# Joining the last three expert blocks to their tokens by products, and a first-layer product ahead of the gate

### Which function is being tuned?

```python
probs = softmax(xf @ gate_w + gate_b)                   # 1024 tokens of a core, 8 experts
gates, expert_idx = top_k(probs, 2)
h = relu(einsum('nc,ech->neh', xf, w1) + b1)             # 256 -> 512
expert_out = einsum('neh,ehc->nec', h, w2) + b2          # 512 -> 256
weights = einsum('nk,nke->ne', gates, one_hot(expert_idx))
out = einsum('ne,nec->nc', weights, expert_out)
x = layernorm(x + out)
```

### What does the change do?

- The last three blocks (20 to 22, `JOINED = 3`) are no longer scattered to HBM. For each, VectorE builds a matrix of 128 rows by 1,024 tokens that holds the row's gate weight in its token's column, and TensorE multiplies it with the block's results, for eight tiles of tokens, into four accumulating PSUM banks.
- `expert_shares` is filled with zeros beforehand, by two DMAs in the first pass, and loaded when block 19 has been scattered. VectorE adds the shares of groups 0 and 1 after block 20 and those of groups 2 and 3 after block 22. TensorE adds the sums of groups 0 and 1 to the banks by an identity product; for groups 2 and 3 VectorE adds the bank to the sum.
- The gate's weights go to HBM in a table of one per place, and GpSimd gathers those of the three blocks' rows after it has scattered block 17.
- The first layer's weights of a block have three buffers in place of two. Their copies for blocks 1 and 2 move behind the last element's normalisation. The product of block 0 moves ahead of the gate's products, that of block 1 to where block 0's was, and two warming rounds are run in place of five.
- The results' PSUM shrinks from two banks to the halves of one, and a block's result now waits for VectorE to have read the one before.

The diff, cut to its core:

```diff
+                shared.fill_shares(sp, i)
...
+    WB = 3
...
-        self.w1_of_block = over_outputs.tensor("w1_of_block", [P, 2, KT, HID])
-        self.hT = over_outputs.tensor("hT", [P, 2, HT, P])
+        self.w1_of_block = over_outputs.tensor("w1_of_block", [P, self.WB, KT, HID])
...
-    shares = nc.dram_tensor("expert_shares", (PLACES, D), F32, kind="Internal").ap()
+    shares = shared.shares
+    row_weights = nc.dram_tensor("row_weights", (PLACES, 1), F32, kind="Internal").ap()
+    JOINED = 3
+    SCATTERED = BLOCKS - JOINED
+    SUMMED = 2
...
+        columns = weights.over_heads.tensor("columns", [P, TOKENS])
+        assert KT * weights.w1_of_block.shape[3] == TOKENS
+        select = [weights.over_heads.tensor("select0", [P, TOKENS]),
+                  w1_of_block[:, SCATTERED % weights.WB].rearrange("p k n -> p (k n)")]
...
-        hps = psum("hps"); yps = psum("yps"); xps = psum("xps", 1); route = psum("route", 1)
-        last_element["bank"] = route[:, 0]
+        place_f = sb("place_f", [P, JOINED, 1]); beyond = sb("beyond", [P, JOINED, 1]); token = sb("token", [P, JOINED, 1])
+        row_weight = sb("row_weight", [P, JOINED])
+
+        hps = psum("hps"); yps = psum("yps", 1); joined0 = psum("joined0", 1); xps = psum("xps", 1); joined1 = psum("joined1", 3)
+        yps = yps[:].rearrange("p a (b d) -> p (a b) d", d=D)
+        last_element["bank"] = joined1[:, 0]
+        joined_bank = lambda g: joined0[:, 0] if g == 0 else joined1[:, g - 1]
+        joined_tile = lambda t: joined_bank(t // GT)[:, t % GT * D:t % GT * D + D]
...
-        used = [len(range(n, BLOCKS, YB)) for n in range(YB)]
+        used = [len(range(n, SCATTERED, YB)) for n in range(YB)]
...
+            sp.wait_ge(weights_made, 1)
+            with nc.allow_non_contiguous_dma(reason="one weight per row, once"):
+                for k in range(TOP):
+                    sp.dma_start(row_weights[k * TOKENS:(k + 1) * TOKENS, :].rearrange("(t p) a -> p (t a)", p=P),
+                                 router.weight[:, k, :]).then_inc(table_stored, 16)
...
-            for b in range(3, BLOCKS):
+            def gather_weights():
+
+                nc.gpsimd.memset(row_weight[:], 0.0).then_inc(row_weight_made, 1)
+                pool.wait_ge(row_weight_made, 1)
+                pool.wait_ge(table_stored, 16 * TOP)
+                for j in range(JOINED):
+                    b = SCATTERED + j
+                    pool.wait_ge(xb_loaded[b % XB], 16 * (b // XB + 1))
+                    nc.gpsimd.indirect_dma_start(row_weight[:, j:j + 1], None, row_weights,
+                                                 bass.IndirectOffsetOnAxis(xb[:, b % XB, D:D + 1].bitcast(I32), 0),
+                                                 bounds_check=PLACES - 1, oob_is_err=False).then_inc(weights_loaded, 16)
+
+            for b in range(3, SCATTERED):
                 scatter(b)
                 gather(b + XB - 2)
+                if b == XB:
+                    nc.gpsimd.iota(columns[:], pattern=[[1, TOKENS]], base=0, channel_multiplier=0,
+                                   allow_small_or_imprecise_dtypes=True).then_inc(columns_made, 1)
+                if b == SCATTERED - JOINED:
+                    gather_weights()
...
-                if b >= 2:
-                    pe.wait_ge(y_made, b - 1)
+                if b >= 1:
+                    pe.wait_ge(y_made, b)
                 if b == 0:
                     for n in range(2, 4):
                         pe.wait_ge(weights.loaded[n], 16 * weights.together)
-                to = yps[:, b % 2, 0:D]
+                to = yps[:, b % 2]
...
+            def join(j, summed=False):
+
+                b = SCATTERED + j
+                pe.wait_ge(y_made, b + 1)
+                pe.wait_ge(select_made, j + 1)
+                for t in range(TT):
+                    mm = multiply(nc, joined_tile(t), select[j % 2][:, t * P:t * P + P], y_sb[:, b % YB], j == 0, True)
+                    if j == JOINED - 1 and t % GT == GT - 1:
+                        mm.then_inc(joined_ps, 1)
+                if j < JOINED - 1:
+                    mm.then_inc(joined, 1)
+
+            def add_own(g):
+
+                pe.wait_ge(sums, (g + 1) * TOP * GT)
+                for t in range(TT)[group(g)]:
+                    multiply(nc, joined_tile(t), ident[:], at(t), False, True)
+
...
-                    if b + 1 < BLOCKS and b + 1 != EARLY:
+                    if 0 < b < BLOCKS - 1 and b + 1 != EARLY:
                         hidden(b + 1)
+                    if SCATTERED < b - 1:
+                        join(b - 2 - SCATTERED)
                     results(b, expert[b])
...
-            for _ in range(5):
+            for _ in range(2):
                 nc.tensor.matmul(last_element["bank"], ident[:], flat(last_element["filler"]), start=True, stop=True, skip_group_check=True)
             fetch(0)
             fetch(1)
+            hidden(0)
             last_element["pe_g"]()
             last_element["pe_l"]()
-            hidden(0)
+            hidden(1)
             last_element["pe_r"]()
             run(0, BLOCKS - 1)
+            join(JOINED - 2)
+            for g in range(SUMMED):
+                add_own(g)
+            join(JOINED - 1)
...
             last_element["act_g"]()
+            rectify(0)
             last_element["act_exponentials"]()
-            rectify(0)
             run(0, BLOCKS - 1)
...
-                    nc.scalar.activation(at(t), at(t), ACT.Identity, bias=shift[:, t:t + 1],
+                    nc.scalar.activation(at(t), joined_tile(t) if g < SUMMED else at(t), ACT.Identity, bias=shift[:, t:t + 1],
...
-                if b >= 2:
-                    ve.wait_ge(h_ps, b - 1)
-                dve.tensor_copy(w1_of_block[:, b % 2].rearrange("p k n -> p (k n)"),
+                if b >= WB:
+                    ve.wait_ge(h_ps, b - WB + 1)
+                dve.tensor_copy(w1_of_block[:, b % WB].rearrange("p k n -> p (k n)"),
                                 W1[:, bass.ds(expert[b], 1)].rearrange("p a k n -> p (a k n)")).then_inc(w_copied, 1)
...
-            copy_weights(0)
-            last_element["add_residual"]()
-            last_element["early_weights"]()
-            copy_weights(1)
-            last_element["normalise"]()
-            last_element["logits"]()
-            last_element["choice"]()
-            last_element["blocks"]()
-            copy_weights(2)
-            last_element["slots"]()
-
-            mark, total = last_element["mark"], last_element["sum"]
-            last_element["order_rest"]()
-            run(0, BLOCKS - 1, {1: [lambda: mark(1)], 2: [lambda: total(1)], EARLY: [lambda: mark(2)], EARLY + 1: [lambda: total(2)],
-                            EARLY + 3: [lambda: mark(3)], EARLY + 4: [lambda: total(3)], EARLY + 6: [last_element["weights"]]})
...
+            def locate():
+
+                for j in range(JOINED):
+                    b = SCATTERED + j
+                    ve.wait_ge(xb_loaded[b % XB], 16 * (b // XB + 1))
+                dve.tensor_copy(place_f[:], xb[:, slot_of:slot_of + JOINED, D:D + 1].bitcast(I32)).then_inc(token_chain, 1)
+                ve.wait_ge(token_chain, 1)
+                dve.tensor_scalar(beyond[:], place_f[:], float(TOKENS), -float(TOKENS), ALU.is_ge, ALU.mult).then_inc(token_chain, 1)
+                ve.wait_ge(token_chain, 2)
+                dve.tensor_tensor(token[:], beyond[:], place_f[:], ALU.add).then_inc(token_chain, 1)
+                ve.wait_ge(columns_made, 1)
+                ve.wait_ge(weights_loaded, 16 * JOINED)
+                ve.wait_ge(token_chain, 3)
+
+            def choose(j):
+
+                if j >= 2:
+                    ve.wait_ge(joined, j - 1)
+                if j == 1:
+                    ve.wait_ge(h_ps, SCATTERED + 1)
+                dve.tensor_scalar(select[j % 2][:], columns[:], token[:, j], row_weight[:, j:j + 1], ALU.is_equal, ALU.mult).then_inc(select_made, 1)
+
+            def note_weights():
+
+                last_element["weights"]()
+                ve.sem_inc(weights_made, 1)
+
+            copy_weights(0)
+            last_element["add_residual"]()
+            last_element["early_weights"]()
+            last_element["normalise"]()
+            copy_weights(1)
+            copy_weights(2)
+            last_element["logits"]()
+            last_element["choice"]()
+            last_element["blocks"]()
+            last_element["slots"]()
+
+            mark, total = last_element["mark"], last_element["sum"]
+            last_element["order_rest"]()
+            run(0, BLOCKS - 1, {1: [lambda: mark(1)], 2: [lambda: total(1)], EARLY: [lambda: mark(2)], EARLY + 1: [lambda: total(2)],
+                            EARLY + 3: [lambda: mark(3)], EARLY + 4: [lambda: total(3)], EARLY + 6: [note_weights],
+                            SCATTERED - 1: [locate, lambda: choose(0)],
```

(54 more changed lines are left out.)

### What does the profiler show before the change?

How to read it: one execution, slowest core, us unless ns; L and a number is a source line. 1 busy time by engine, 2 the same in 40 slices (tenths; PEclk the granted TensorE clock), 3 DMA queues, 4 the chain that set the end, 5 groups by cost and what they waited for, 6 DMA issues and landing times.

```text
span 458.0 us, 9576 instructions; the slowest of 8 cores (445.3 to 458.0 us)
## 1 busy us (share of the span) xinstructions
PE 383.0 (84%) x3356; PEld 310.5 (68%) x3356; DVE 297.5 (65%) x794; ACT 209.0 (46%) x587; POOL 161.7 (35%) x271
## 2 busy tenths in 40 slices
PE   5798979898989999999999999868598398999700
PEld 4475656666876788688877877546487397999600
DVE  0999796977477864877968796984474054332154
ACT  3433443444469864766566665630132223343103
POOL 4100201010026433333563245635427436653302
PEclk9999999998999999999999999999699799999955
DMA  6992152523004702030211029494202202521062
GB/s 139 275 300 108 50 164 92 163 92 93 1 2 110 173 13 93 0 93 3 93 47 48 1 91 293 124 245 150 58 24 84 73 16 76 159 69 45 2 183 92
DMA packets 34926, 45.07 MB, mean 98 GB/s; under 512 B 7389, under 2 KB 29152, under 8 KB 33984
## 3 DMA queue, kind: packets, MB, share of 16 engines
q1 hardware_dynamic: 31904, 37.09, 28.0%
q0 software_dynamic: 2976, 7.38, 5.1%
HBM read 30.79 MB, written 14.58 MB: 99 GB/s over the span
## 4 chain that ended last, share of the span: by engine, by line
PE 53%; DVE 21%; issue 7%; ACT 6%; DMA 4%; POOL 3%; another core or an unknown queue 3%; DVEq 1%; ACTq 0%; POOLq 0%; SPq 0%
PE g_ps L68 8%; PE e_yps L68 6%; PE e_hps L68 6%; PE c_score L1356 4%; PE c_ring L1370 4%; PE c_ring L61 4%; PE c_ring L1386 3%; PE c_ring L63 3%; PE c_ring L62 3%; PE g_grp L446 3%; DVE c_top L1593 2%; ACT g_diagonal L618 2%; DVE c_PT L1588 1%; DVE e_acc L2337 1%
## 5 line engine op out<-in xcount | busy, mean ns | idle before, releaser
L1273 POOL TENSOR_SCALAR c_E<-c_E,c_recip 128x256 f32<-128x256 f32 x128 | 60.3, 490 | 78.7 <-DVE c_recip L1599 78.7
L1529 ACT ACTIVATE c_E<-c_score,c_bias 128x256 f32<-128x256 f32 x128 | 58.9, 482 | 2.6 <-DVE c_bias L1595 2.6
L68 PE MATMUL e_yps<-e_w,e_hT 128*128 x184 | 45.2, 391 | 7.0 <-ACT e_hT L2247 7.0
L68 PE MATMUL e_hps<-e_xbT,e_w_of_block 128*128 128x128 f32 x368 | 47.0, 283 | 1.9 <-DVE e_w_of_block L2292 1.9
L2247 ACT ACTIVATE e_hT<-e_hps,e_b_cols 128x128 f32<-128x128 f32 x92 | 26.2, 367 | 47.2 <-PE e_hps L68 32.1
L68 PEld LDWEIGHTS e_hps<-e_xbT,e_w_of_block 128*128 128x128 f32 x368 | 44.9, 198 | 2.7 <-issue 2.5
L68 PEld LDWEIGHTS e_yps<-e_w,e_hT 128*128 128x128 f32 x184 | 34.3, 196 | 11.2 <-issue 7.2
L1593 DVE TENSOR_REDUCE c_top<-c_score 128x4 f32<-128x1024 f32 x32 | 39.0, 1218 | 4.0 <-PE c_score L1356 3.9
L1370 PE MATMUL c_ring<-s_ident,c_E 128*128 128x128 f32 x256 | 36.2, 279 | 6.3 <-POOL c_E L1273 3.4
L1370 PEld LDWEIGHTS c_ring<-s_ident,c_E 128*128 128x128 f32 x256 | 27.8, 142 | 15.5 <-issue 8.7
L2112 POOL DMA_INDIRECT expert_shares<-e_y_sb,e_xb x23 | 25.8, 1120 | 33.4 <-DVE e_y_sb L2303 29.7
(11 more groups left out here) (264 smaller groups left out, 977.5 us busy)
## 6 DMA issues: line engine op xcount, KB each, us to landing
e_w<-in_L_ffn_w_dram SPq DMA_DIRECT2D x16, 512.0 KB, 8.1
cross_values<-g_staged SPq DMA_DIRECT2D x3, 1024.0 KB, 4.0
dispatched_rows<-s_unfilled SPq DMA_DIRECT2D x1, 3036.0 KB, 19.6
c_V<-cross_values SPq DMA_DIRECT2D x2, 1024.0 KB, 6.4
e_share<-expert_shares SPq DMA_DIRECT2D x8, 256.0 KB, 5.2
g_x_in<-in_x_dram SPq DMA_DIRECT2D x4, 256.0 KB, 8.1
g_contexts<-in_ctx_dram SPq DMA_DIRECT2D x4, 256.0 KB, 9.4
c_w_values<-in_L_xattn_w_kv_dram SPq DMA_DIRECT2D x2, 512.0 KB, 10.0
```

The source lines that it names most:

```text
L68: return nc.tensor.matmul(out, w, m, start=first, stop=last, skip_group_check=True)
L1273: ins = nc.gpsimd.tensor_scalar(e, e, recip[:, p % 4, j, tt:tt + 1], 1.0, ALU.mult, ALU.mult)
L1529: ins = nc.scalar.activation(E[:, p % 4, j, tt, :], score[:, 2 * (p % 2) + j, tt, :], ACT.Exp, bias=bias[:, p % 4, j, tt:tt + 1], scale=SCALE,
```

### How fast was the old version?

| | before |
|---|---|
| median of 3 runs | 462.79 us (461.33 to 466.03) |
| the profiled execution: time, span of its slowest core | 459.76 us, 458.0 us |
| spans of the eight cores | 445.3 to 458.0 us |
| busy, share of the span: TensorE, VectorE, ScalarE, GpSimd | 84%, 65%, 46%, 35% |
| the chain that ended last: TensorE, VectorE, issue, ScalarE, DMA, GpSimd | 53%, 21%, 7%, 6%, 4%, 3% |

### What was expected?

It took VectorE to bound the stretch from gate to late blocks, then TensorE, then a scatter, a load and VectorE at the end. Gate 3.0 us and end 0.3 us off 462.8 gave 459.5 us, range 454.5 to 465.0.

### What happened to the run time?

The kernel now needs 4.2% more time.

| | before | changed |
|---|---|---|
| time, median of 4 runs each | 462.06 us (458.20 to 466.03) | 480.61 us (476.44 to 483.76) |
| profiled execution: time, span of its slowest core | 459.76, 458.0 us | 483.76, 481.8 us |
| spans of the eight cores, profiled execution | 445.3 to 458.0 us | 456.2 to 481.8 us |

The ratio to the kernel before is 1.042 (95% interval 1.023 to 1.061): slower, where 459.5 us and a gain were forecast.

What follows compares the result with a forecast made beforehand.

Steps and rivals of the forecast that it cites:

- the gate's stretch gives 3 us: Last element's gate: two weight copies, about 1.5 us each, move into VectorE's wait for logits; late blocks start about 3 us earlier.
- the end gives 0.3 us: Behind the last blocks: additions and statistics of the last two groups end near 451.1 us instead of 451.4, gaining 0.3 us.
- The wait: Ahead of the last block: VectorE reads block 21 near 435.5 us rather than 430.2, so TensorE waits over 2 us.
- the products behind the wait: TensorE's products after block 21's read: 1.7 + 3.5 + 1.7 + 3.5 us, ending near 446.3 us.
- TensorE might fall to half clock in that wait: Last 10 us of products lengthen by 7 us or more, to 466.5 us; slower by over 1% had chance 0.16.
- a wait of 8.6 us on an unknown queue: Near 355 us in the kernel: assumed to stay as it is, 8.6 us.

### Why was the prediction wrong?

The main cause of the loss is the table of gate weights. The change writes 2,048 single floats to neighbouring words of HBM, by two DMAs of 1,024 pieces of 4 bytes each, to let GpSimd look up the weights of the joined blocks' rows. The DMAs that run beside them, above all the gathers that bring the next blocks' rows, then land after 17 to 29 us instead of about 3, and TensorE stands still. With this store alone added to the kernel before, cores 0 to 3 took 458.6 us instead of 445.7 us, 2.9% longer. With the pieces made 32 bytes wide, cores 0 to 3 of the changed kernel took 444.6 and 445.7 us on two chips, 1.1 and 1.2 us under the kernel before on the same chips, where they had taken 463.1 us with the pieces of 4 bytes. The whole kernel, 1.042 of the kernel before with those, came back to level with it (460.5 and 461.0 us against 457.1 to 462.0 us on the second chip).

The step of the prediction that failed is a term that it put at nothing without a reason, the store of the table: its sum was "462.8 - 3.0 - 0.3 = 459.5 us", and the store and look-up of the table are not in it. The table is 8 KB beside the 45 MB that the kernel moves. A view that could have warned is the count of packets: a source that strides through partitions with 4-byte destinations makes one packet of each word, 2,048 of them, against 7,389 under 512 B in the whole kernel before. Their number alone does not make the loss either: the same 2,048 pieces, each to its own 512 bytes of HBM, left cores 0 to 3 at 445.6 us. A store that nobody waits for is still on the path when it slows the transfers that somebody waits for.

The other steps, one by one:

- That the gate's stretch gives 3 us, as two copies of weights leave the path between the gate's steps: right in size. The whole front part in the kernel before (three weight buffers, both copies and two products moved, fewer warming rounds) took cores 0 to 3 from 445.7 to 442.7 us. The share of the two copies in that was not shown apart.
- That the end gives 0.3 us: mis-sized. From the read of block 19 to the last variance the change took 30.1 us where the kernel before took 28.5 us, so it lost 1.6 us. The wait was as forecast: VectorE sums two groups of shares before it reads block 21, and TensorE waits, 3.7 us on the slowest core of the changed kernel (1.8 to 4.3 us over the eight). The mis-sized term is the products behind the wait, which the sum priced at full clock: the last block's result and the joining products and additions behind it took 12.3 us on six cores of the changed kernel (10.6 and 13.6 us on the other two), and 10.5 us on every core once the wait was gone. That is 1.8 us of the 1.9 us by which the end was missed.
- That TensorE might fall to half clock in that wait and stretch the last products by 7 us or more, the forecast's way to be slower, at 466.5 us: it fell, on seven of eight cores, but on the slowest core the clock was back after 3.4 us (459.99 to 463.40), so it cost about 2 us, not 7. It is not what made the kernel slower.
- That a wait of 8.6 us on an unknown queue, near 355 us, stays: it did, with 8.77 us on the slowest core.

With the table in wide pieces and VectorE's first sums moved behind its read of block 21, the kernel took 0.990 of the kernel before (0.985 to 0.994), with the end at 25.3 us instead of 28.5 us. That kernel is not yet one to use: its table is not in the order of places, so three blocks' rows carry other tokens' weights. The look-up would have to be reordered to match, which was not tried.

What stays open is a part of the size. The store alone, added to the kernel before, cost 12.9 us on cores 0 to 3, and the change lost 18.5 us, although its front part gains 3 us and its end loses under 2. By stretches the gap is smaller: from the first gather behind the gate to the read of block 19, the cores took 68.3 us before, 83.2 us with the store alone and 85.8 us in the changed kernel (means of eight, one profile each), so 14.9 of 17.5 us there come with the store alone. The slowest core of the changed kernel took 95.8 us in it, and the runs are of different chips. No run tells what the remaining 2.6 us of the mean and the long stretch of that core come from.

### What carries over to other kernels?

Price every new DMA by its pieces and by where they go, not by its bytes: words of HBM that are neighbours should leave as one piece, and if the data lie across partitions, change the order of the table rather than the access pattern. Ask of a transfer that nobody waits for which transfers run beside it. When work is moved into the gaps of an engine that others wait for, put it behind the result that is needed next; here that order alone was worth 4.5 us on cores 0 to 3, more than the visible wait (2.8 us, the median of these four), because TensorE also came out of the wait at half clock and lost another 1.8 us.

### What did the runs show of the hardware?

- 2,048 pieces of 4 bytes to neighbouring words of HBM delayed other DMAs for some 20 us (one gather 27.4 us). The same number at steps of 512 bytes did not, with the same number of packets on the page (37,006), and 256 pieces of 32 bytes, neighbours as well, did not. The Trainium skill, "DMA: Bandwidth & Descriptors", Specifications, says that below 512 B the DMA engines read, modify and write. This case agrees that such writes can be dear, but size alone does not explain it, since the spaced pieces are as small and the pieces of 32 bytes are below 512 B too; that many read-modify-writes of the same lines queue behind each other would fit, and is argued here, not shown. The same page's Rules for kernel authors say that a strided last dimension becomes one descriptor per element and should be made contiguous; the trace agrees, with 2,080 more packets on the queue when the store alone is added to the kernel before (33,984 against 31,904). With 256 pieces in place of 2,048 the changed kernel's queue has 1,792 packets fewer (34,272 against 36,064).
- The delay may reach beyond the core that writes. On core 7 of the changed kernel the gather was issued at 391.84 and landed at 415.7, and the core's own store was issued only at 403.54; up to 402 us, still ahead of it, ScalarE had stood 9.00 us, VectorE 8.07 us and TensorE 3.02 us at a time. The other cores' stores were issued at 377.9 to 390.8, each by its own core's time. A load of 1 MB by the same core ran from 390.45 on as well; the kernel before has that load too, and no gather in its chain there. This is a sign, not a proof: a store on one core alone was not tried.
- The stall is not confined to gathers: with the store alone in the kernel before, ScalarE waited 7.04 us, 5 to 12 us behind the store's issue, for something that the timeline gives as "remote". What that was, no run tells.
- In the changed kernel with the pieces of 32 bytes, after an idle stretch of 2.3 us in the middle of full-clock work, TensorE's granted clock was 0.50, 1.2 in place of 2.4 GHz, for the next 3.4 us, and then 1.00 again; with VectorE's sums moved and the idle stretch gone it stayed at 1.00. The length of the gap alone did not decide it: behind gaps of 2.4 and 2.8 us in the last block of two other cores it stayed at 1.00 as well.
